# Linear attention without values: X by keys, states by Wo, and the division while summing

**Profile.** The page is one execution under the profiler, slowest core; times in us unless marked ns, Lnnn a source line. Parts: engine busy times, 40 slices in busy tenths (PEclk is TensorE's granted clock), DMA queues, the critical chain, the costliest instruction groups (busy, mean ns, idle before and its releaser), DMA issues.

```text
span 288.8 us, 5341 instructions; the slowest of 8 cores (282.3 to 288.8 us)
## 1 busy us (share of the span) xinstructions
PE 263.4 (91%) x2101; PEld 203.3 (70%) x2101; DVE 152.0 (53%) x377; ACT 132.3 (46%) x251; POOL 102.2 (35%) x113
## 2 busy tenths in 40 slices
PE   0399999999999999999999979999999989989774
PEld 0278799788887889989966438678657728545574
DVE  5699998989676797494356101342121123023325
ACT  2876333999499984663143214324231312134110
POOL 8525153678334460427313040600202314361200
PEclk9999999999999999999999999999999999999959
DMA  5947772599700399952279979799498997991142
GB/s 135 261 132 206 214 186 75 150 303 178 181 2 2 109 292 280 349 110 106 93 152 177 291 233 285 260 296 315 165 259 308 288 300 296 319 338 42 34 142 73
DMA packets 20857, 57.30 MB, mean 198 GB/s; under 512 B 4208, under 2 KB 12656, under 8 KB 17888
## 3 DMA queue, kind: packets, MB, share of 16 engines
q1 hardware_dynamic: 16720, 30.21, 37.8%
q0 software_dynamic: 3104, 26.17, 27.9%
q10 hardware_dynamic: 1008, 0.58, 0.7%
HBM read 49.05 MB, written 4.69 MB: 186 GB/s over the span
## 4 chain that ended last, share of the span: by engine, by line
PE 53%; DMA 19%; DVE 12%; ACT 8%; issue 3%; POOL 2%; ACTq 1%; SPq 0%; DVEq 0%
PE ring L574 21%; PE ring L765 9%; PE ring L579 7%; PE ring L780 6%; DMA exps_vf<-we,weight_row 5%; DMA qk_parts<-we 5%; ACT exps_vf L793 5%; DMA kstack<-we,weight_row 5%; DVE minus_max L953 4%; DMA exps_vf<-wf 2%; PE ring L584 2%; PE ring L605 2%; DMA raw_a<-wa 2%; PE ring L600 2%; PE ring L772 1%
## 5 line engine op out<-in xcount | busy, mean ns | idle before, releaser
L793 ACT ACTIVATE exps_vf<-ring 128x512 f16<-128x512 f32 (+2 forms) x108 | 57.1, 754 | 32.3 <-PE ring L765 21.1
L527 POOL TENSOR_TENSOR Wa_lo<-raw_a,Wa_hi 128x512 fp32r<-128x512 f32 x20 | 26.0, 1313 | 61.1 <-ACT Wa_hi L793 61.0
L574 PE MATMUL ring<-Wa_hi,xT_hi 128*128 128x256 f32 x128 | 38.1, 298 | 0.3 <-DVE xT_lo L950 0.3
L574 PE MATMUL ring<-Wa_hi,xT_lo 128*128 128x256 f32 x128 | 36.2, 282 | 0.0
L574 PE MATMUL ring<-Wa_lo,xT_hi 128*128 128x256 f32 x128 | 36.1, 282 | 0.0
L533 POOL TENSOR_TENSOR exps_vf<-exps_vf 128x512 f16<-128x512 f32 x23 | 27.7, 1220 | 19.8 <-ACT exps_vf L793 19.8
L1170 DVE TENSOR_TENSOR exps_vf<-ring,exps_vf 128x512 f32<-128x512 f32 (+1 forms) x12 | 8.3, 691 | 45.7 <-PE ring L765 45.7
L574 PEld LDWEIGHTS ring<-Wa_hi,xT_hi 128*128 128x128 f32 x128 | 24.4, 191 | 2.8 <-issue 1.2
L953 DVE TENSOR_REDUCE minus_max<-ring 128x1 f32<-128x512 f32 (+3 forms) x56 | 25.6, 528 | 0.1
L793 ACT ACTIVATE Wa_hi<-raw_a 128x512 fp32r<-128x512 f32 x32 | 19.4, 643 | 11.2 <-PE ring L574 7.0
L574 PEld LDWEIGHTS ring<-Wa_lo,xT_hi 128*128 128x128 f32 x128 | 24.4, 191 | 0.1
(11 more groups left out here) (217 smaller groups left out, 665.3 us busy)
## 6 DMA issues: line engine op xcount, KB each, us to landing
raw_a<-wa SPq DMA_DIRECT2D x32, 256.0 KB, 3.8
spare<-we SPq DMA_DIRECT2D x2, 1536.0 KB, 9.7
qk_parts<-we SPq DMA_DIRECT2D x2, 1536.0 KB, 11.9
exps_vf<-we SPq DMA_DIRECT2D x2, 1536.0 KB, 13.1
x_places<-empty_row SPq DMA_DIRECT2D x1, 1560.0 KB, 17.8
qstack<-qk_parts SPq DMA_DIRECT2D x12, 128.0 KB, 2.9
kstack<-qk_parts SPq DMA_DIRECT2D x12, 128.0 KB, 2.4
qstack<-we SPq DMA_DIRECT2D x1, 1536.0 KB, 8.7
```

What stands on the lines that cost most here:

```text
L527: last = nc.gpsimd.tensor_tensor(Wa[1][:, c % 2, j, :], raw_a[:, j, :], Wa[0][:, c % 2, j, :].bitcast(F32), ALU.subtract)
L574: last = nc.tensor.matmul(to, left(a, c), right(b, c), start=n == 0, stop=n == len(pairs) - 1)
L793: return nc.scalar.activation(to, src, func, **kw)
```

**Old kernel.**

| what | value |
|---|---|
| time, median of 3 (range) | 292.49 us (291.32 to 293.16) |
| profiled execution: time, span of its slowest core | 290.58 us, 288.8 us |
| spans of the 8 cores | 282.3 to 288.8 us |
| PE / PEld busy | 263.4 us (91%) / 203.3 us (70%) |
| DVE / ACT / POOL busy | 152.0 (53%) / 132.3 (46%) / 102.2 us (35%) |
| chain that ended last: PE, DMA, DVE, ACT | 53%, 19%, 12%, 8% |
| remainder of a float32r split, PSUM to SBUF, 128x512, on DVE | 689 ns each |
| DVE norm (128x4) and reciprocal (128x8) | 154 and 203 ns each |
| HBM read and written | 49.05 and 4.69 MB |

**Reference program.**

```python
# linear attention: 32 heads of 64, hidden 256
q = relu(x @ Wq); k = relu(x @ Wk); v = x @ Wv        # (s, 2048), 32 heads
kv = einsum('bhsd,bhse->bhde', k, v)                  # 64 x 64 for each head
qkv = einsum('bhsd,bhde->bhse', q, kv)
normalizer = clip(einsum('bhsd,bhd->bhs', q, k.sum(axis=2)), 1e-06, None)
out = (qkv / normalizer) @ Wo + bo
# second branch, x unnormalised
h = softmax attention(rmsnorm(x)); x2 = x + h @ Wo_f
moe = top-2 of 8 experts: Wd @ (silu(Wg @ xn) * (Wu @ xn))
result = x + out + x2 + moe
```

**Modification.** The values v are no longer computed. Instead `g` is X (256 features) by the keys, with float32r parts of both, and Wv transposed times `g` gives the transposed states (kvt). The last feature of X is replaced by ones, which gives the key sums. Since a row of X sums to zero, the last row of Wv is subtracted from all its rows (wv) to make up for it. The states are multiplied by Wo (m), which gives 64 x 256 for each head. In P each head's queries are multiplied by that and by the key sums (258 columns, contraction over the 64 partitions of one head), the two heads of a pair in turn and in different banks. VectorE divides and adds each product into `acc` in one instruction. Keys, queries and M are now split into two parts. The steps v, kv, o, oT, y and the splitting of Wv and Wo are gone, and SCHEDULE is new.

```diff
-PIECES = "kvqo"
+PIECES = "kq"
 SCHEDULE = """
...
-    G dn ew U W/dve q kv jT G put put put hT U dn G put U W/dve hT oT hT dn dn res put o o o o oT oT put put fin y
-    fin fin y fin
+    q ew ew jT hT G U dn ew hT ew g dn ew wv/dve put m kvt jT P q put G P U jT P hT G U put dn hT G U dn put put hT m
+    dn P P put put P P P fin fin fin fin
 """
+        **{s: [(s, c) for c in chunks] for s in ("wv", "g", "kvt", "m")},
+        "P": [("P", c, p, half) for c in chunks for p in range(CP) for half in range(2)],
-RING = OWN["pe"]
+RING = [(s, n) for s in OWN["pe"] for n in range(4 if s[0] == "P" else 1)]
...
-                elif kind == "kv":
-                    w.on("act", ("k", s[1], 1))
-                    w.on("act", ("v", s[1], 1))
+                elif kind == "g":
+
+                    w.on("pool", ("xh",))
+                    pe.wait_ge(constants, CONSTANTS)
+                    w.on("dve", ("k", s[1], 1))
+                    for d in range(DC):
+                        last = products(to[:, d * CW:(d + 1) * CW], lambda a, t: x_ones[a][:, t, d * P:(d + 1) * P],
+                                        lambda b, t: k[b][:, t, :], NT)
+                elif kind == "kvt":
...
                     for p in range(CP):
-                        last = plain(to[:, p * 2 * VW:(p + 1) * 2 * VW], lambda t: k[:, t, p * P:(p + 1) * P],
-                                     lambda t: v[:, t, 2 * p:2 * p + 2, :], NT)
...
+                        of_pair = slice(p * P, (p + 1) * P)
+                        plain(to[:, of_pair], lambda d: value_weight(s[1])[:, d, of_pair], lambda d: g[:, s[1] % 2, d, of_pair], DC)
+                        last = plain(to[:, CW + 2 * p:CW + 2 * (p + 1)], lambda _: g[:, s[1] % 2, DC - 1, of_pair],
+                                     lambda _: ident[:, P - 2:P], 1)
+                elif kind == "m":
...
                     for p in range(CP):
-                        last = plain(to[:, p * 2 * VW:(p + 1) * 2 * VW], lambda _: q[:, p, s[2] * P:(s[2] + 1) * P],
-                                     lambda _: kv[:, p, :], 1)
-                elif kind == "oT":
-                    w.on("dve", ("o", s[1], NT - 1))
-                    last = transposes(to, o, s[2])
-                elif kind == "y":
...
+                        last = plain(to[:, p * D:(p + 1) * D], lambda _: kvt[:, p, :], lambda _: raw_a[:, RAW_O, p * D:(p + 1) * D], 1)
+                elif kind == "P":
+
+                    _, c, p, half = s
+                    w.on("dve", ("m", c))
+                    w.on("dve", ("q", c, p))
                     for n in range(2):
-                        t = 2 * s[2] + n
-                        last = products(to[:, n * D:(n + 1) * D], lambda a, p: oT[p // CP][a][:, p % CP, t * P:(t + 1) * P],
-                                        lambda b, p: chunk_weight(b, c0 + p // CP, j)[:, p % CP, :], 2 * CP)
+                        t = 2 * half + n
+                        for at, (a, b) in enumerate(PRODUCTS):
+                            for h in range(2):
+                                of_head = slice(h * LD, (h + 1) * LD)
+                                last = nc.tensor.matmul(bank(s, 2 * h + n)[:, 0:MW], q[c % 2][a][of_head, p, t * P:(t + 1) * P],
+                                                        M[b][of_head, c % 2, p, :], start=at == 0, stop=at == len(PRODUCTS) - 1)
...
+                elif kind == "k":
+                    at = slice(2 * s[2], 2 * s[2] + 2)
+                    last = nc.vector.scalar_tensor_tensor(k[1][:, at, :], src.rearrange("p (t n) -> p t n", t=2), 0.0,
+                                                          k[0][:, at, :].bitcast(F32), ALU.max, ALU.subtract)
+                elif kind == "q":
+                    hi, lo = (part[:, s[2], :] for part in q[s[1] % 2])
+                    last = nc.vector.scalar_tensor_tensor(lo, src, 0.0, hi.bitcast(F32), ALU.max, ALU.subtract)
...
+                elif kind == "P":
...
                     link(ins)
                     link(nc.vector.reciprocal(rnorm[:], norm[:]))
...
+                    for n in range(4):
+                        t = 2 * s[3] + n % 2
+                        if n >= 2:
+                            dve.wait_ge(dve_link, marks_of[n - 2])
+                        last = nc.vector.scalar_tensor_tensor(acc[:, t, :], bank(s, n)[:, 0:D], rnorm[:, n:n + 1], acc[:, t, :],
+                                                              ALU.mult, ALU.add)
```

More of the change, by code:

```diff
@@ L37 @@
 HC = CW // LD
-VW = LD + 1
+MW = D + 2
 FH, FD = 16, 16
@@ L69 @@
 K_PARTS = (0, 1, 2, 0, 1, 0)
-PIECES = "kvqo"
+PIECES = "kq"
+RAW_V, RAW_O = 2, 4
 PW = DC * CW
@@ L75 @@
 SCHEDULE = """
[L76 to L80, removed]
@@ L86 @@
-    G dn ew U W/dve q kv jT G put put put hT U dn G put U W/dve hT oT hT dn dn res put o o o o oT oT put put fin y
-    fin fin y fin
+    ln ln ln1 ln1 xs xs wf xs xs wf wf x2T x2T xn xn xn xn wv W kf xT xT qf W xh W vf k k kf qf g sc sa sa W sb sb sa
+    sa k sa k sc sc sc sa sa W sb sb g xb sb sb sb sa sb mp vf q sa sa mx wv q W W k k zc/pool fill sa sc za/pool
+    za/pool sb sb sb zb sa sc zb/pool sc za/pool sa zc/pool kvt sb sc zb za/pool AV zc/pool sa sa zb/pool zb/pool sb
+    q sb za/pool sb sb zb/pool sa mp za/pool m AV za za kvt mx wv zb/pool zb ew g zc/pool AV ew zc za/pool za/pool P
@@ new lines @@
+    k zb zb/pool wv/dve AV za/pool k zc/pool P zb zb/pool AV za/pool za/pool P m za q W W zb/pool P AV zb zb/pool kvt
+    zc zc/pool P za zb za ew ew g AV AV ew m foT foT P yf yf ew res rms xm q k k mT mT P logits q W top rank P kvt W
+    g wv k P scatter scatter k scatter scatter m scatter P g P q scatter scatter scatter q W P q kvt jT wv W q W/dve
+    G U m jT jT hT P wv places dn ew G ew U jT put P hT G P dn ew ew U jT P kvt G U put P jT hT k m W P dn put k hT
+    ew ew P G U q hT P dn dn g P ew ew k ew ew jT G U q jT q q hT kvt P dn W/dve G U P G ew ew k hT U jT put put dn P
@@ L98, in all_steps @@
         "wf": [("wf", n) for n in range(3)],
[L100 to L104, removed]
+        "W": [("W", c, j) for c in chunks for j in range(len(PIECES))],
+        **{s: [(s, c, n) for c in chunks for n in range(2)] for s in ("k", "q")},
+        **{s: [(s, c) for c in chunks] for s in ("wv", "g", "kvt", "m")},
+        "P": [("P", c, p, half) for c in chunks for p in range(CP) for half in range(2)],
         **{s: [(s, h) for h in range(FH)] for s in ("sa", "sb", "za", "zb")},
         **{s: [(s, p) for p in range(PAIRS)] for s in ("sc", "zc", "AV")},
-        **{s: [(s,)] for s in ("xb", "rms", "xm", "logits", "top", "rank", "places", "res", "fill")},
+        **{s: [(s,)] for s in ("xb", "xh", "rms", "xm", "logits", "top", "rank", "places", "res", "fill")},
         "scatter": [("scatter", n, t) for n in range(TOP) for t in tiles],
@@ L111, in all_steps @@
     }
[L114 removed]
+LOW_BY = {"W": "pool", "wv": "pool", "za": "dve", "zb": "dve", "zc": "dve"}
 def order():
@@ L139 @@
 }
-SWITCHES = {("xs", NT - 1): ACT.Exp, ("foT", DC - 1): ACT.Sqrt, ("rms",): ACT.Exp, ("top",): ACT.Silu}
+SWITCHES = {("vf", 1): ACT.Exp, ("foT", DC - 1): ACT.Sqrt, ("rms",): ACT.Exp, ("top",): ACT.Silu}
 FETCHES = ("scatter", "ew", "put")
 Z_KINDS = ("za", "zb", "zc")
-DVE_ALONE = ("kv", "o", "y", "sa", "sb", "sc", "AV", "yf", "logits", "rank", "jT", "U")
+DVE_ALONE = ("kvt", "P", "sa", "sb", "sc", "AV", "yf", "logits", "rank", "jT", "U")
 XS_BY = ("dve", "dve", "act", "act")
 def takes_part(e, s):
-    if s[0] == "o" and e == "dve":
-        return s[2] % 2 == 1
     if s[0] == "xs":
@@ L159 @@
 INDEX = {e: {s: n for n, s in enumerate([s for s in OWN[e] if s[0] not in FETCHES])} for e in OWN}
-RING = OWN["pe"]
-RING_AT = {s: n for n, s in enumerate(RING)}
+RING = [(s, n) for s in OWN["pe"] for n in range(4 if s[0] == "P" else 1)]
+RING_AT = {u: n for n, u in enumerate(RING)}
 Z_AT = {s: n for n, s in enumerate([s for s in ORDER if s[0] in ("za", "zb", "zc")])}
@@ L164 @@
 SPLIT_IN_3 = [s for s in ORDER if s[0] in ("qf", "kf", "vf")]
-TO_ACC = [s for s in ORDER if s[0] in ("xb", "y", "res", "fin")]
+TO_ACC = [s for s in ORDER if s[0] in ("xb", "P", "res", "fin")]
 def program(nc, x, wa, wf, we, wr, w_ln1, w_ln2, bo, out, x_places, rows_store):
@@ L223, in program, with value_weight @@
         wf_o = sb("wf_o", [P, DC, D])
-        oT = [[t[:] for t in x2T], [t[:, 0:2].rearrange("p n c d -> p (n c d)").rearrange("p (c s) -> p c s", c=CP) for t in F]]
-        raw_a = sb("raw_a", [P, len(PIECES), PW])
+        x_ones = parts("x_ones", [P, NT, D])
+        q = [[t[:] for t in x2T], [t[:, 0:2].rearrange("p n c d -> p (n c d)").rearrange("p (c s) -> p c s", c=CP) for t in F]]
+        raw_a = sb("raw_a", [P, RAW_O + 1, PW])
         Wa = parts("Wa", [P, 2, len(PIECES), PW])
-        back = raw_a[:].rearrange("p a n -> p (a n)").rearrange("p (n t d) -> p n t d", n=TOP, t=NT)
+        last_row = sb("last_row", [P, CW])
```

(122 more changed lines are left out.)

71 lines of the change are left out of this document (22 added, 49 removed), and 2 rows, old and new, of the table ENGINES.

**Estimate beforehand.** The prediction took TensorE, busy 91% at full clock, as the bound. Some 10 us saved there, less 2 us for VectorE and perhaps another for DMA, was to give 284 us, range 275 to 293.

**After the run.** Change in run time: +7.3%.

The changed kernel takes 313.43 us (median of 4 runs, 311.89 to 315.75) beside 292.83 us for the kernel before on the same chip. The ratio is 1.0735, with a 95% interval of 1.0559 to 1.0912: slower by 7%. The profiled execution took 315.75 us, its cores 300.0 to 314.0 us.

What follows compares the result with a forecast made beforehand.

Steps and rivals of the forecast that it cites:

- The saving on TensorE: Matmuls per chunk: 7.2 us added for 8.5 removed, 1.3 us less in each of 8 chunks, some 10 us.
- The removed kv and o: Linear attention's states and queries by them: 16 matmuls per chunk removed, 1.8 us.
- kvt and m: Transposed states and these by Wo: added TensorE work of some 1.0 us per chunk.
- The 0.4 us a chunk for changing the layout: In P on TensorE: some 0.4 us per chunk added for changing the layout.
- Row halves overlap: P's matmuls on 64 rows each start together in pairs: 24 pairs at 0.12 us, 2.9 us per chunk.
- The strongest case on the other side: Row halves do not overlap: P costs 5.8 us per chunk, 13 us of loss, about 303 us; slower overall 0.14.
- Nearly all on the path: Some 10 us less TensorE work, nearly all of it expected to shorten the kernel's time.
- 45 us more work: VectorE: 67 us for P steps and 22 for remainders against some 40 removed, about 45 us more.
- 2 us of loss: Given back for VectorE, already busy between 30 and 60 us, and for P holding four of eight banks: 2 us.
- The sums: VectorE in each of 32 P steps: four sums of about 0.42 us each.
- ScalarE and GpSimd relieved without gain: Splitting fewer weights frees both engines, without gain on the path.
- The microsecond put down for the DMA engines: DMA share of 0.96 takes perhaps another microsecond, as the gathers can hardly come faster.

**Why the prediction was wrong.**

Forecast were 284 us, faster; measured were 313.4 us, slower by some 21. The main cause is that the change takes 7 to 11 us out of TensorE's work but leaves it standing still for 56.0 us instead of 25.4 us, and behind the longest of these waits its clock was at half for a while. Three parts of the change account for the 21 us, and undoing them one on top of the other leads back to 292.2 us, the time of the kernel before (medians of two to eight executions):

- The new order issues two expert weights of 1.5 MB just ahead of the 8 KB transfers with the softmax row maxima. Those landed after up to 11.1 us instead of 3.6 us, TensorE stood for 8.6 us, and its clock was then 0.5 for some 5 us of full work. With the weights held back until those transfers had landed the kernel took 305.7 instead of 313.8 us: 8.1 us.
- The constant fill of kstack went from GpSimd (3.5 us) to the head of VectorE's queue (6.9 us), so the first matmul came at 14.0 instead of 9.6 us. With the fill back on GpSimd as well: 301.5 us, 4.2 us less. Alone it gave 3.1 us.
- VectorE makes four sums in each P step (queries by states and Wo), and P's next matmuls wait for the banks. A kernel that makes one sum of four and leaves out the rest, on top of the two repairs: 292.2 us, 9.3 us less. Without the repairs the same cut gave only 4.5 us; there TensorE still stood for 8.8 us, and its clock was 0.65 between 140 and 150 us.

That the sizes add up to the loss (8.1 + 4.2 + 9.3 = 21.6 us) holds in this order of undoing; undone alone, the last two gave 3.1 and 4.5 us. The forecast gain is not in it: with all three undone the kernel is as fast as the one before and not 8 us faster. In one profiled execution of it the experts' first matmul on one weight slot still came at 151.0 to 159.7 us on three cores, where it was at 146.7 before; why is not shown. A move of the routing ahead in the list brought nothing (302.1 us beside 301.5), as a P step then waited 6.6 us for VectorE.

Point by point:

**The saving on TensorE: about right in sum, wrong in parts.** Forecast were 10 us. With both repairs and one sum of four the least busy core had 251.9 us of work against 259.2 before, 7.3 us less; a core of that kernel with mean clock 0.982 had 252.1 against 263.4 for one at 0.988 before, 11.3 us less. Two of its terms were wrong. The removed kv and o were counted as 16 matmuls of 0.11 us a chunk; the profile has 256 rows for 8 chunks, 32 a chunk, as each plain float32 matmul shows twice, so they cost 3.6 us and not 1.8. (kv are the states, o the queries by them; kvt and m are the transposed states and these by Wo.) For the same reason kvt and m cost 1.23 + 0.87 = 2.1 us and not 1.0. By those the saving would be 2.0 us a chunk, 16 us in all; 7 to 11 were seen, and the runs do not say what took the rest. The 0.4 us a chunk for changing the layout had no row behind it. In the changed kernel the second pair of a P step starts 0.22 us after the first (297.59 and 297.81 us) and the others 0.12 us apart: 0.1 us more for each of a chunk's four steps. The same gap stands behind the first matmul of a step on all rows (78.50 and 78.71 us), so it is not shown to be the layout.

The terms do not give the number either: 292.5 less 10, plus 2 for VectorE and 1 for the DMA, is 285.5 us and not 284, and 13 us of loss give 305.5 us or more and not 303.

**Row halves overlap: right.** P's matmuls use 64 of TensorE's rows, and two of them, for two heads, were expected to run at the same time, as two on different column halves do in the experts of the kernel before. The strongest case on the other side was that they do not, and 303 us. They do. The chain's row of one P step, and three timeline rows of P in the changed kernel (each x2 is the pair):

```profile
205.12 0.91 PE ring L718 x12
```
```profile
298.05 0.28 PE L718 MATMUL ring<-M_hi,x2T_hi 64*128 64x258 f32 x2
298.17 0.28 PE L718 MATMUL ring<-M_lo,x2T_hi 64*128 64x258 f32 x2
298.29 0.28 PE L718 MATMUL ring<-M_hi,x2T_lo 64*128 64x258 f32 x2
```

A pair starts every 0.12 us, the pace of one matmul of 256 columns on all rows in the kernel before (12 in 1.43 us). The Trainium skill, "TensorEngine Tiling (Array Packing)", section "Key Properties", says that different tiles can run matmuls in parallel; the trace agrees. The kernel was slow for another reason, and slower than this rival's 303 us.

**"Nearly all on the path": wrong, and this is the step that failed.** The prediction took TensorE to be full before and after, and counted the 10 us saved as time saved. The work fell, but TensorE's idle time went from 25.4 to 56.0 us: the list is new, and no term stood for what a new list sets next to what. The wait for the row maxima, 8.1 us with its half clock, came from two lines of SyncE's queue that the diff's text hardly shows.

**VectorE: the load was seen, its price was not.** Forecast were 45 us more work (its terms, 67 + 22 - 40, give 49) and 2 us of loss. It became 56 us more. The sums cost what was put down: 53.1 us for 128, 0.415 each. Not counted were the fill, 6.9 us, and 8 of the 40 remainders of splits (16 of keys, 16 of queries, 8 of M: 27.2 us in place of 22). The loss is 9.3 us for three quarters of the sums alone, and this term was mis-sized most. VectorE needs 2.0 us for a P step in a row of them, TensorE 0.7 to 0.9, and only two P steps fit into the eight banks. At the end VectorE works off five of them without a break, while TensorE waits for banks to do the last three, where the kernel before still had a row of matmuls to do:

```profile
299.03 1.66 DVE L1110 SCALAR_TENSOR_TENSOR acc<-ring,rnorm,acc 128x256 f32<-128x256 f32 x4
...
306.93 1.66 DVE L1110 SCALAR_TENSOR_TENSOR acc<-ring,rnorm,acc 128x256 f32<-128x256 f32 x4
```

That is 9.6 us from the first of these to the end of the last (306.93 + 1.66 - 299.03).

**The clock: missing.** The mean granted clock of the slowest core was 0.988 before and 0.953 after. At two levels, 1 and 0.5, that is 2 x 0.012 x 288.8 = 7 us against 2 x 0.047 x 314.0 = 30 us at half clock. Some 9 of the 30 lie in the last 14 us, where TensorE has little to do (mean clock 0.68 there, 2 x 0.32 x 14); some 10 lie around the stall, half of them idle and half full of work, and some 10 between 150 and 180 us (clock 0.83, 2 x 0.17 x 30), where TensorE was busy for 23.5 us. The Trainium skill, "TensorE: Matmul & The Clock Gate", section "What's actually happening", says that an idle TensorE is gated to 1.2 GHz; the fall at 87 us, with TensorE empty since 83, agrees. Between 120 and 150 us the clock fell on some cores of an execution and not on others with nearly the same busy time (26.25 and 26.39 us of 30); why, stays open.

**ScalarE and GpSimd relieved without gain: half right.** ScalarE's busy time fell from 132.3 to 117.3 us. GpSimd's did not fall: 102.2 us before, 103.8 us after, even without the fill. The microsecond put down for the DMA engines was not measured apart.

**What to carry to other kernels.**

Where an engine is over 90% busy, price a change by its work and also by the waits that it makes: an idle stretch of 8.6 us cost TensorE a further 5 us at half clock. Keep a small transfer that an engine is about to wait for ahead of the large prefetches, not behind them: 8 KB took up to 11.1 us behind 3 MB and at most 2.1 us without. When TensorE's products are to be read out by one engine, compare both per step; here 2.0 us on VectorE stood against 0.7 to 0.9 us on TensorE with only two steps' worth of banks between them.

**What the runs showed of the hardware that was not expected.**

VectorE's L1164 (a product of two SBUF inputs, summed up), 0.42 us by itself, took 2.61 us beside a GpSimd addition of 2.63 us. Start and duration, changed kernel:

```profile
129.44 0.42 DVE L1164 CUSTOM_DVE_ANT_0 x_rows<-xn 128x256 f32<-128x256 f32 x1
129.48 2.63 POOL L604 TENSOR_TENSOR acc<-acc,xn 128x1024 f32<-128x1024 f32 x1 [12.97 <-DVE xn L1159]
...
129.79 2.61 DVE L1164 CUSTOM_DVE_ANT_0 x_rows<-xn 128x256 f32<-128x256 f32 x1
```

The addition was over at 132.11 us, the long instruction at 132.40 us. With the addition moved behind the scatters, all four took 417 to 424 ns, and the addition 2.41 us. The Trainium skill, "SBUF — State Buffer", section "Who interferes with whom", says that a VectorE instruction with two SBUF inputs contends with a GpSimd instruction that reads SBUF; both rows agree.

A fill of the same bytes took VectorE 6.88 us as 8192 16-bit elements and GpSimd 3.50 us as 4096 words of 32 bits; whether the engine or the width makes the difference, no run tells.
